# Low-rank factors in 128 rows instead of 48, and other PSUM banks for the gate, up and low-rank products

**Trace summary.** How to read it: one execution, slowest core, us unless ns; L and a number is a source line. 1 busy time by engine, 2 the same in 40 slices (tenths; PEclk the granted TensorE clock), 3 DMA queues, 4 the chain that set the end, 5 groups by cost and what they waited for, 6 DMA issues and landing times.

```text
span 932.8 us, 13300 instructions
## 1 busy us (share of the span) xinstructions
PE 890.5 (95%) x4767; PEld 710.1 (76%) x4767; DVE 553.3 (59%) x1511; ACT 464.0 (50%) x1182; POOL 239.0 (26%) x292
## 2 busy tenths in 40 slices
PE   7999999999858899999999999999998899999997
PEld 6677788887747677777877878778776688888886
DVE  5776652226867777777777777777776732232222
ACT  3322210002767888887888878888886200011000
POOL 3000403001445445345343454433531030000000
PEclk8999999999979999999999999999999999999999
DMA  9944320002201001111011110110200590001001
GB/s 306 372 197 186 136 97 1 0 1 100 76 0 46 20 27 46 46 46 35 12 47 46 46 46 1 46 46 27 70 25 1 239 426 12 0 1 46 1 1 45
DMA packets 17313, 68.15 MB, mean 73 GB/s; under 512 B 2080, under 2 KB 3632, under 8 KB 14432
## 3 DMA queue, kind: packets, MB, share of 16 engines
q1 hardware_dynamic: 17120, 66.94, 19.3%
q10 hardware_dynamic: 128, 0.37, 0.1%
HBM read 47.90 MB, written 19.40 MB: 72 GB/s over the span
## 4 chain that ended last, share of the span: by engine, by line
PE 84%; ACT 6%; DVE 5%; issue 2%; POOL 1%; DMA 1%; SPq 0%; DVEq 0%; POOLq 0%; ACTq 0%
PE bank L550 26%; PE bank L573 12%; PE bank L743 11%; PE bank L793 9%; PE bank L776 7%; PE bank L761 7%; ACT PR L996 2%; PE bank L706 2%; ACT SB L983 1%; PE bank L721 1%; PE bank L723 1%; PE bank L722 1%; PE bank L724 1%; PE bank L725 1%; PE bank L521 1%
## 5 line engine op out<-in xcount | busy, mean ns | idle before, releaser
L550 PE MATMUL bank<-XT,W 128*128 128x512 f32 x1056 | 252.5, 394 | 4.2 <-POOL W L409 2.6
L550 PEld LDWEIGHTS bank<-XT,W 128*128 128x128 f32 x1056 | 198.2, 189 | 48.1 <-issue 5.1
L996 ACT ACTIVATE PR<-PR,low 128x512 f32<-128x512 f32 (+3 forms) x256 | 142.3, 557 | 56.0 <-DVE low L1311 55.4
L867 ACT ACTIVATE S<-bank 128x512 f32<-128x512 f32 x44 | 26.3, 598 | 256.4 <-PE bank L550 256.4
L1121 DVE TENSOR_TENSOR H<-bank,S 128x512 f32<-128x512 f32 x44 | 30.4, 690 | 196.2 <-PE bank L550 196.2
L743 PE MATMUL bank<-KT,QH 128*128 128x512 f32 (+3 forms) x512 | 134.0, 343 | 2.3 <-DVE low L1311 2.3
L469 POOL TENSOR_TENSOR QF<-QF,SB 64x512 f32<-64x512 f32 x64 | 82.0, 1281 | 205.2 <-DVE SB L1300 202.7
L1311 DVE CUSTOM_DVE_ANT_0 PR<-bank,mask 128x512 f32<-128x512 f32 (+3 forms) x256 | 115.1, 485 | 8.8 <-PE bank L743 5.9
L761 PE MATMUL bank<-ident,PR 128*128 128x128 f32 x640 | 102.2, 275 | 9.0 <-DVE PR L1322 6.9
L573 PE MATMUL bank<-W,HH 128*128 128x512 f32 x352 | 109.8, 393 | 0.2 <-issue 0.2
L793 PE MATMUL bank<-WVO,OT 128*128 128x512 f32 x384 | 101.3, 401 | 1.2 <-DVE QF L1298 1.2
(11 more groups left out here) (111 smaller groups left out, 1132.3 us busy)
## 6 DMA issues: line engine op xcount, KB each, us to landing
w_scratch<-W SPq DMA_DIRECT2D x11, 1536.0 KB, 5.7
W<-w_scratch SPq DMA_DIRECT2D x11, 1536.0 KB, 19.7
PV<-in_pair_v SPq DMA_DIRECT2D x16, 576.0 KB, 3.9
WF<-in_ffn_w SPq DMA_DIRECT2D x10, 768.0 KB, 12.6
PQ<-in_pair_q SPq DMA_DIRECT2D x16, 448.0 KB, 4.7
out<-xres SPq DMA_DIRECT2D x2, 1024.0 KB, 4.2
xres<-in_x SPq DMA_DIRECT2D x4, 256.0 KB, 5.5
xres<-in_x SPq DMA_DIRECT2D x1, 1024.0 KB, 14.1
```

The lines of the kernel that those rows point to most:

```text
L550: mm = pe.matmul(b[:], W[slot(j)][:, 2 * i + w, k * P:(k + 1) * P], XT[:, x, k, :], start=(k == 0 and w == 0 and x == 0), stop=(k == KD - ...
L996: nc.scalar.activation(PR[:, u % 4, i:i + N], PR[:, u % 4, i:i + N], ACT.Exp, bias=low[:, u % 4, q:q + 1], scale=-1.0, accum_out=sums[:, u ...
```

**Starting point.**

| | us |
|---|---|
| median of three runs (lowest, highest) | 937.17 (935.69, 938.99) |
| profiled execution, its time | 934.55 |
| profiled execution, its span | 932.8 |
| TensorE matmuls busy in the span | 890.5 (95%) |
| VectorE busy | 553.3 (59%) |
| ScalarE busy | 464.0 (50%) |
| GpSimd busy | 239.0 (26%) |

**Reference program.**

```
def matmul_lora(x, w, a, b):          # rank 16
    return x @ w.T + (x @ a.T) @ b.T

gate = matmul_lora(n, gate_w, gate_a, gate_b)     # 512 -> 1376
up   = matmul_lora(n, up_w, up_a, up_b)
y    = matmul_lora(silu(gate) * up, down_w, down_a, down_b)
x = x + 0.5 * y                       # n is the layer norm of x
x = x + attention(layernorm(x))
x = x + 0.5 * feed_forward(layernorm(x))
```

**Patch.** The tiles `LP` and `LT` that hold the low-rank factors get 128 rows. Two memsets on VectorE fill them with zeros at the start, and ScalarE's first copy waits for both; the copies write rows 0 to 47 as before, and the matmuls of `delta` read all 128 rows. The gate product is always in bank 0 and waits for the previous silu, the up product always in bank 1 and waits for the previous multiplication. Low-rank products from the tenth on alternate between banks 2 and 3, and each waits for the addition of the one but last instead of the last. The turned inputs of the next chunk use banks 2, 3, 0 and 1.

```diff
-                LP = sb("LP", [LROWS, LP_WIDTH], F32R, stage)
-                LT = sb("LT", [LROWS, 2, LT_WIDTH], F32R, stage)
+                LP = sb("LP", [P, LP_WIDTH], F32R, stage)
+                LT = sb("LT", [P, 2, LT_WIDTH], F32R, stage)
...
-            if c == 0:
-                return bank[(2 + t) % 4]
-            return bank[(3, gu_bank(0, HT - 2, 1), gu_bank(0, HT - 1, 0), gu_bank(0, HT - 1, 1))[t]]
-
-        def gu_bank(c, j, i):
-            return (2 * (c * HT + j) + i) % 3
+            return bank[(2 + t) % 4]
 
         def delta_bank(d):
-            return bank[{1: 0, 2: 1, 3: 2, 5: 4, 6: 5, 7: 6, 8: 7}.get(d, 3)]
+            return bank[(3, 0, 1, 2, 3, 4, 5, 6, 7)[d] if d < 9 else 3 - d % 2]
...
-                if d == 9:
-
-                    pe.wait_ge(s_full, 5)
-                if d >= 10:
-
-                    pe.wait_ge(s_full, d)
+                if d in (9, 10):
+
+                    pe.wait_ge(s_full, d - 5)
+                if d >= 11:
+
+                    pe.wait_ge(s_full, d - 1)
...
-                if i == 0 and m >= 2:
-
-                    pe.wait_ge(s_mul[n], m - 1)
-                if i == 1 and m >= 1:
-
-                    pe.wait_ge(s_silu[n], m)
-                if n == 0 and m == 1 and i == 0:
-
-                    pe.wait_ge(s_full, 4)
-                b = bank[gu_bank(c, j, i)]
+                if m >= 1:
+
+                    pe.wait_ge((s_silu, s_mul)[i][n], m)
+                b = bank[i]
...
-                if t == 1:
-                    pe.wait_ge(s_mul[n], (c + 1) * HT - 1)
...
-                nc.scalar.copy(LT[:, j % 2, :], WF[slot(j)][0:LROWS, 4, 0:LT_WIDTH]).then_inc(s_lthi, 1)
+                nc.scalar.copy(LT[0:LROWS, j % 2, :], WF[slot(j)][0:LROWS, 4, 0:LT_WIDTH]).then_inc(s_lthi, 1)
...
+                act.wait_ge(s_zero, 2)
                 act.wait_ge(s_lp_in, 16)
-                nc.scalar.copy(LP[:], LPraw[:]).then_inc(s_lphi, 1)
+                nc.scalar.copy(LP[0:LROWS, :], LPraw[:]).then_inc(s_lphi, 1)
...
+                nc.vector.memset(LP[:].bitcast(F32), 0.0).then_inc(s_zero, 1)
+                nc.vector.memset(LT[:].bitcast(F32), 0.0).then_inc(s_zero, 1)
```

More of the change, by code:

```diff
@@ L178, in prog @@
         s_raw = [sem(f"s_raw{j}") for j in range(HT)]
+        s_zero = sem("s_zero")
         s_lphi = sem("s_lphi")
@@ L866, in silu @@
                     act.wait_ge(s_mul[n], m - 1)
-                nc.scalar.activation(S[:, j % 2, :], bank[gu_bank(c, j, 0)][:], ACT.Silu).then_inc(s_silu[n], 1)
+                nc.scalar.activation(S[:, j % 2, :], bank[0][:], ACT.Silu).then_inc(s_silu[n], 1)
             def first_chunk():
@@ L1120, in hidden @@
                 dve.wait_ge(s_up[n], m + 1)
-                nc.vector.tensor_tensor(H[:, r, :], bank[gu_bank(c, j, 1)][:], S[:, r, :], ALU.mult).then_inc(s_mul[n], 1)
+                nc.vector.tensor_tensor(H[:, r, :], bank[1][:], S[:, r, :], ALU.mult).then_inc(s_mul[n], 1)
                 if j >= 2:
```

**Effect.** The edit saved 1.4% of the run time.

| | us |
|---|---|
| before, median of 4 runs | 937.07 |
| after, median of 4 runs (lowest, highest) | 924.28 (923.25, 925.03) |
| ratio of the times, 95% interval | 0.9861, 0.9841 to 0.9881 |
| profiled execution after, its time and its span | 923.25, 921.5 |

A forecast was written before the change was run, and what follows sets the result against it. It took TensorE to bound the kernel in the first pass over the feed-forward weights. Gains of 9.0 (steps) + 1.8 (wait) + 0.7 (ahead of it) = 11.5 us gave 925.7 us, range 922.0 to 930.5.

The forecast's parts named there:

- The main cause: First feed-forward weight pass: TensorE loses about 0.2 us going into 48-row products and 0.2 coming back; 128 rows remove both.
- The term of the steps: First feed-forward weight pass: a loop step falls from 10.37 to 9.25 us, 1.12 less; eight such steps give 9.0 us.
- The term of the start: Before the steady steps: two low-rank banks remove a 1.8 us wait for VectorE's addition; ahead of it 0.7 us more.
- What was said to cost nothing: Memsets on idle VectorE before the first input tile; up product's wait on the previous multiplication, covered by the 2.72 us gate block.
- The strongest other way: Small products between large ones stretch whatever their rows; only the wait goes, eaten by added wait or memsets: 937 us.

**Why the prediction was right, and where its sum was off.**

**The main cause was right.** It was that a low-rank product over 48 rows, between matmuls over 128, makes TensorE lose about 0.2 us going in and 0.2 us coming back. Around a single-matmul product that is what 128 rows gave back: the product fell from 0.43 to 0.23 us and the block of twelve behind it from 2.92 to 2.72. Around a four-matmul product it is less, 0.19 (0.59 to 0.40) and 0.14 us (2.93 to 2.79). With the 128 rows alone, in the old banks, the kernel took 927.91 us against 935.24; with the new banks alone 933.49. So the rows bring most of the gain, and the traces put 7.68 us of it in the first chunk with the rows alone, 2.11 with the banks alone and 10.71 with both.

**It is how many rows the small products read, in a step between 64 and 96, and not their length.** Products of the same length over 64 rows stretch the blocks as those over 48 do (2.92 us, seven steps in 72.70 us against 72.71); over 96 rows they hardly do (65.80 us, against 65.15 over 128). Over 48 and 64 rows the weight load of a single-matmul product starts only with its matmul, after 0.35 us in which no weights are loaded, and the next load after another 0.25 us. Over 96 and 128 rows it starts 0.22 to 0.23 us earlier than its matmul, and nothing stands idle. By these rows what is lost each way is about the time of one weight load, 0.19 us, which no longer runs behind the matmul ahead. The Trainium skill, under "TensorEngine Tiling (Array Packing)", Tiling Modes, has heights of 128, 64 and 32 rows, and says: "Changing tiling mode (not just tile) drains the TensorE". The traces agree with it, if 48 and 64 rows run at the height of 64 and 96 rows at that of 128, and they give the price here, 0.33 to 0.40 us for a change and the way back; no run shows the mode itself. The 80 added rows cost TensorE next to nothing: from 40 to 100 us a weight load for a four-matmul product took 186 ns over 48 rows and 190 over 128. Under "TensorE: Matmul & The Clock Gate", LDWEIGHTS, the Trainium skill lets the columns alone set the time of a weight load, and the two figures agree with that.

**The term of the steps was too large.** The prediction had eight steps of 1.12 us, 9.0 us. Between the single-matmul products of the fourth and the last tile lie seven steps, each 1.08 us shorter (72.71 - 65.15 = 7.56 us), and behind them one product and one block, 0.40 us: 7.96 us. The count was one too high, and the predicted step of 9.25 us left out that a block behind a four-matmul product still takes 2.79 us, not 2.72. The prediction also gave the whole term to the rows. With the rows alone seven steps took 66.11 us, because a product then waits in most steps for VectorE to empty the single bank; the last 0.96 us of the 7.56 needs the second bank as well.

**The term of the start was right in sum.** The prediction had 1.8 us for the wait on VectorE's addition and 0.7 us for the rest, 2.5 in all. From the end of the first gate block to the product of the fourth tile the traces have 2.75 us and, with the changed kernel measured a second time, 2.50. The rest is small because TensorE reaches the first down block earlier, but then waits 1.11 us instead of about 0.2, until VectorE has taken the ninth low-rank product out of the last of the four banks that this block needs.

**What was said to cost nothing did.** The memsets take 1.34 and 0.70 us and end 2.20 us before the first input tile comes. The up product's wait for the previous multiplication cost nothing: with the new banks and 48 rows seven steps took 72.71 us, as before.

**The sum came out near the time partly by luck.** The prediction said 11.5 us. In the traces the first chunk gave 10.71 us, and 10.46 with the changed kernel measured a second time; the medians showed 12.8 in the first measurement (11.1 to 14.9 by the interval) and 11.3 in the second (10.2 to 12.9). Between the spans of the first two traces it is 11.3 us (932.8 - 921.5), and what separates that from 10.71 is mostly TensorE's clock. The first gate block ran in 3.01 us at 2.4 GHz; in the trace before and in the second one after it took 5.46 us at 1.2. That put the first trace 2.06 us ahead at the end of that block. It lost 1.24 us again between 220 and 250 us, most of it where twelve matmuls took 2.80 us, with a mean clock of 0.62 from 222 to 225 us, that took 1.77 in the trace before:

```profile
220.51 2.80 PE bank L646 x12
```

```profile
233.27 1.77 PE bank L658 x12
```

So 2.06 + 10.71 - 1.24 = 11.5 us, near the 11.3. The second trace, with the block at 5.46 us as before, is 10.4 us ahead in its span (932.8 - 922.4), which is what the first chunk gave to within 0.1 us: apart from the clock, the gain reached the end as predicted. The two measured gains differ mostly through the kernel before, whose median was 937.07 us in the first measurement and 935.08 in the second; that of the changed kernel was 924.28 and 923.83. The executions of one kernel differ along with their mean granted clock, as in eighteen executions of the kernel before, from 934.34 us at 0.989 to 939.01 at 0.983; that the clock is the cause in each wasn't shown.

**The strongest other way did not happen.** It was that the stretch belongs to small products of any height. The changed kernel still has all of them, and a block behind one of four matmuls keeps only 0.07 us of it.

**What to carry to other kernels.**

A matmul over 48 or 64 rows between matmuls over 128 costs more than its own time: look at the block behind it as well, here 0.20 us, and compare it with the same block where no such matmul stands ahead. If all the short ones can be filled with zeros to 128 rows, that loss goes, and the zeros cost next to no time on TensorE; here 96 rows did nearly as well. The rows have to be cleared once, where an engine is idle. When a stage gets faster, look again at the buffers that were just large enough: the single bank cost one wait of 1.8 us before, and 0.16 us in most steps once the steps were 9% shorter.

**What the runs showed of the hardware that was not expected.**

- The loss is smaller around four products than around one: 0.33 us against 0.40 for going in and coming back. And also at full height four 128-column matmuls leave 0.07 us on the block behind them, a single 512-column one nothing (2.79 and 2.72 us).
- Products over 96 rows make every block near them 0.02 to 0.03 us longer than those over 128, 0.65 us in seven steps. The cause is open.
- The same kernel had its clock at 1.2 GHz at different moments of the first 24 us: from between 12 and 13 us to 16 in one execution, and in another from between 16 and 17 us to between 23 and 24. In the first the clock fell about 1 us after an idle stretch of TensorE of 2.86 us had ended, in the second in the course of one of 2.81 us. The first gate block took 3.01 us at the higher level and 5.46 at the lower, and at its end the two executions were 1.97 us apart, in a comparison of about 12.
- With one bank for the low-rank products the medians lost 4.9 us against the changed kernel, the first chunk only 2.88. In the traces the lag grew from 2.95 us at 222 us to 4.64 at 284 us, in attention, where the mean clock was 0.86 from 240 to 300 us against 0.89; whether that belongs to the kernel or to the execution was not tried.
